# Two graph layers on eight cores: part of each column's cells loaded inside the next row, sums in the order of loads, and another rule for choosing slots

## The chip, the cores and the metric

The kernel runs on all 8 cores of one Trainium2 chip, one program for all, each core with its own data. The metric is the device time in microseconds of the slowest core. A profiled execution gives each core's span, from its first instruction to its last, and one trace per core.

## The reference

```python
h = jnp.maximum(_layernorm(x), 0.0)          # x: 4096 x 128, f32
a = adj + jnp.eye(n)                         # adj: 4096 x 4096, f32
d = jax.lax.rsqrt(jnp.sum(a, axis=1))
x = x + d[:, None] * a * d[None, :] @ (h @ L0_weight) + L0_bias
h = jnp.maximum(_layernorm(x), 0.0)
msg = h @ L1_W + L1_B
sens = jnp.exp(-(1.0 / adj - 1.0) ** 2 / (2.0 * 0.25))
x = x + jnp.where(adj < 1.0, sens, 0.0) @ msg
```

## The kernel before

A core owns 512 rows of the output. The first layer is needed whole by everyone (the second layer reads all 4096 nodes), so each core computes all of it: the whole matrix of 64 MB passes through each core once, and a part of it twice.

**Cells.** The 3584 rows that a core doesn't own are cut into 14 row pairs of 256 (`STEPS`), and the 4096 columns into 16 column pairs of 256 (`PAIRS`). A cell (r, g) is row pair r by column pair g, 256 KB. The own 512 rows are eight pieces of 1 MB (`adj_own`), which stay on the chip, since the second layer needs them. `store` has 89 slots of one cell; the own pieces lie in its first 32 slots, four for each piece, which hold ordinary cells until the piece is loaded.

**Steps.** The product of a cell (r, g) needs the degrees of the nodes of column pair g, and these are the sums of whole matrix rows, so of row pair g. TensorE works through steps s = 0 to 13. In step s it multiplies all cells of column pair s, seven times one pair of row pairs (j = 0 to 6, row pairs 2j and 2j+1; called a pair below), each into its own PSUM bank. The degree of s+1 is a small set of matmuls (L484) put into this order after the first `DEGREE_AT[s]` pairs; ScalarE then makes the scaled `support` of s+1 (L613 to L639), which TensorE waits for before step s+1. A pair is one matmul of 512 columns for each of two tiles (L502) if its two slots are in order and less than 32 apart, and two of 256 (L507) if they aren't. Each f32 matmul is two records in the trace, so a pair is four records of L502 or eight of L507. The own pieces' products (L521) stand ahead of the pairs of their step.

**Loads.** One queue, SyncE's, issues all matrix loads in the order of `order_of_loads`: row 0, and then for each s the row pair s+1 (its cells g = s to 15) and column pair s (its cells r = s+2 to 13). They are cut into groups of up to four cells. A queue entry waits until its slots are free: `summed` when the former cell was needed only for the sum, `multiplied` when it was needed for a product. Own pieces are queued behind the row and column of their `OWN_LOAD` step, and each waits for its four slots (L423, with the waits at L366 and L367). What is queued behind waits too.

**Cells loaded twice.** `AGAIN` gives, for a column pair, how many of its rows are dropped after their sum and loaded again ahead of their product.

**Sums.** VectorE sums each cell: rows into `row_part` (L761 to L789), then folded to `row_sum` (L794, L799), columns into `col_sum` (L811, L814, L817), own pieces into `own_sum` (L846). It takes the loads of row s and column s-1 in the order in which they are numbered. `add_own_products` adds a finished group of own products to `own_acc` and frees their bank; its place is after the row (`ACC_EARLY`) or after the own sums. The degree's matmuls wait for that addition (`own_out`).

**Second layer's weights.** The own pieces are turned into edge weights, two tiles at a time: a mask on VectorE (L824), four operations on ScalarE (L650 to L655), a product on VectorE (L830), one more on ScalarE (L659). `EDGE_TILES` says at which step how many tiles are masked; the later operations follow one, two and three steps behind. Times from 15 on lie in the tail.

**The tail.** After the degrees of the own rows (L478), `finish` adds column pairs 14 and 15 and the residual for each of eight slabs, and the second layer's norm, projection and product follow in a pipeline.

**The planner.** `place` gives each load its slots. It keeps a clock of loads, sums and products with the constants `CELL_TIME` to `TOKENS_END`. `best_slots` looks for slots at a constant stride. Its first key is the wait that it reckons plus a price for a stride over 1 (`SPREAD`); the others are how long the slots would be free otherwise and a price for pairs that lie apart (`APART`). A load of several cells is cut if its price is over `AT_ONCE`. `fits` lets a cell lie in an own piece's slots only if its last product comes ahead of the degree of that piece's `OWN_LOAD` step.

Of the kernel before, what the change touches and what calls it, by code (L numbers as in the profile page):

```python
# [38 lines left out]
SLOTS = 89  # L39
# [17 lines left out]

AGAIN = {11: 2, 12: 1, 13: 9, STEPS: STEPS, STEPS + 1: STEPS}  # L60
OWN_LOAD = [7, 7, 9, 10, 10, 11, 11, 13]
EDGE_TILES = {8: 2, 9: 6, 10: 2, 11: 2, 12: 4, 13: 4, 14: 2, 17: 4, 18: 4, 19: 2}
EDGES_FROM = min(EDGE_TILES)
DEGREE_AT = [2, 3, 4, 5, 6, 4, 3, 3, 4, 5, 2, 4, 4, 4]
OWN_AT = 0
OWN_LATE = 0
CONSTS_AT = 9
ACC_EARLY = (7, 9, 10, 11, 12,)
OWN_PRODUCT = [max(s + OWN_LATE, min(2 * p + 2, STEPS)) for p, s in enumerate(OWN_LOAD)]

CELL_TIME, PRODUCT_TIME, SUM_TIME, DEGREE_TIME, SCALE_TIME = 0.839, 2.288, 0.861, 3.181, 4.524
DMA_START, PE_START, TOKENS_END = 8.0, 40.053, 21.45
APART = 14.301
SPREAD, AT_ONCE = 0.869, 0.027


class Load:
# [9 lines left out]
def order_of_loads():  # L87

    def groups(kind, line, first, end):
        cells = [(line, n) if kind == "row" else (n, line) for n in range(first, end)]  # L90
        return [Load(kind, cells[a:a + GROUP]) for a in range(0, len(cells), GROUP)]

    loads = groups("row", 0, 0, PAIRS)
    for s in range(STEPS):
        if s + 1 < STEPS:
            loads += groups("row", s + 1, s, PAIRS) + groups("column", s, s + 2, STEPS)
        if s + 2 in AGAIN and s + 2 < STEPS:
            loads += groups("again", s + 2, 0, AGAIN[s + 2])
    for r in range(0, max(AGAIN.values()), GROUP):
        for g in range(STEPS, PAIRS):  # L100
            loads += groups("again", g, r, min(r + GROUP, AGAIN[g]))
    return loads
# [23 lines left out]
def dropped(cell):  # L126

    return cell[0] < AGAIN.get(cell[1], 0)


def place():

    wanted, work = order_of_loads(), order_of_products()
    load_of, row_end = {}, {}
    for n, load in enumerate(wanted):
        load_of.update((c, n) for c in load.cells)
        if load.kind == "row":
            row_end[load.cells[0][0]] = n  # L140
    used_up, degree_at, items = {}, {}, []
    for item in work:
        if item[0] == "degree":
            degree_at[item[1]] = sum(x[0] == "cells" for x in items)
        if item[0] == "cells":
            used_up.update(((r, item[1]), sum(x[0] == "cells" for x in items)) for r in item[2])
        items.append(item)

    own_from = [degree_at[s] for s in OWN_LOAD]
    own_after = [row_end[s] for s in OWN_LOAD]  # L150

    slot_of, loads = {}, []
    use = [-1] * SLOTS
    holder = [None] * SLOTS
    per_piece = OWN_SLOTS // PIECES
    done, product_end, turn = [], [], 0
    sum_end = []
    clock = {"dma": DMA_START, "dve": PE_START, "pe": PE_START, "support": PE_START}

    def run_products():  # L160

        nonlocal turn
        while turn < len(work):
            item = work[turn]
            if item[0] == "degree":
                last = row_end[min(item[1], STEPS - 1)]
                if last >= len(done):
                    return
                clock["pe"] = max(clock["pe"], done[last][1]) + DEGREE_TIME
                clock["support"] = clock["pe"] + SCALE_TIME  # L170
            elif item[0] == "own":
                clock["pe"] += OWN_PRODUCT.count(item[1]) * PIECE_K * PRODUCT_TIME / STEP_T
            else:
                last = max(load_of[r, item[1]] for r in item[2])
                if last >= len(done):
                    return
                started = max(clock["pe"], done[last][0], clock["support"] if item[2][0] == 0 else 0)
                clock["pe"] = started + PRODUCT_TIME * len(item[2]) / STEP_T
                product_end.append(clock["pe"])
            turn += 1  # L180

    def free_until(slot):

        if slot < OWN_SLOTS:
            return own_from[slot // per_piece]
        if EDGE0 <= slot < XB0:
            return degree_at[EDGES_FROM]
        return degree_at[STEPS - 1] if XB0 <= slot < XB0 + XB else len(used_up)

    def fits(cell, slot, n, held):  # L190

        if not held:
            if slot < OWN_SLOTS:
                return n <= own_after[slot // per_piece]
            if EDGE0 <= slot < XB0:
                return n <= row_end[EDGES_FROM]
            return not XB0 <= slot < XB0 + XB or n <= row_end[STEPS - 1]
        if used_up[cell] >= free_until(slot):
            return False

        return cell[1] < STEPS or slot >= XB0 + XB or MSG0 + max(cell[0] // 2 - 3, 0) <= slot < EDGE0

    def apart(cell, slot):

        other = slot_of.get((cell[0] ^ 1, cell[1]))
        return other is not None and not 0 < (slot - other) * (1 if cell[0] % 2 else -1) < 32

    def best_slots(cells, kind, n):
        best = None
        held = [kind == "again" or not dropped(c) for c in cells]  # L210
        ends = [used_up[c] if h else 0 for c, h in zip(cells, held)]
        for stride in range(1, 32):
            for a in range(SLOTS - stride * (len(cells) - 1)):
                slots = [a + stride * i for i in range(len(cells))]
                if not all(fits(c, x, n, h) for c, x, h in zip(cells, slots, held)):
                    continue
                last = max(use[x] for x in slots)
                if last >= len(product_end):
                    continue
                free = max([product_end[last] if last >= 0 else TOKENS_END if max(slots) >= XT0 else 0]  # L220
                           + [sum_end[holder[x]] for x in slots if holder[x] is not None])
                wait = max(free - clock["dma"], 0)
                spare = sum(free_until(x) - e for x, e in zip(slots, ends))
                spare += APART * sum(apart((r, g), x) for (r, g), x, h in zip(cells, slots, held) if h)
                apart_cost = SPREAD * len(cells) if stride > 1 and len(cells) > 1 else 0
                cost = (wait + apart_cost, wait, spare, max((holder[x] if holder[x] is not None else -1) for x in slots), stride, a)
                if best is None or cost < best[0]:
                    best = (cost, slots)
            if len(cells) == 1:
                break  # L230
        return best

    for n, load in enumerate(wanted):
        cells = load.cells
        while cells:
            options = {m: best_slots(cells[:m], load.kind, n) for m in range(len(cells), 0, -1)}
            options = {m: x for m, x in options.items() if x}
            if not options:
                raise ValueError(f"no slot for {load.kind} {cells[0]}")
            count = next((m for m, x in options.items() if x[0][0] <= AT_ONCE), max(options))  # L240
            cost, slots = options[count]
            part = Load(load.kind, cells[:count])
            part.slots = slots
            part.after = max(use[x] for x in slots) + 1
            part.over = max((holder[x] for x in slots if holder[x] is not None), default=-1)
            part.over_tokens = any(holder[x] is None and x >= XT0 for x in slots)
            loads.append(part)
            clock["dma"] += cost[1] + CELL_TIME * count
            if load.kind != "again":
                clock["dve"] = max(clock["dve"], clock["dma"]) + SUM_TIME * count  # L250
            sum_end.append(clock["dve"])
            for c, x in zip(part.cells, part.slots):
                slot_of[c], holder[x] = x, len(loads) - 1
                use[x] = used_up[c] if load.kind == "again" or not dropped(c) else -1
            cells = cells[count:]
        done.append((clock["dma"], clock["dve"]))
        run_products()
    return loads, work, slot_of, [n + 1 for n in use], holder
# [709 lines left out]
```

## Time and profile before

| | us |
|---|---|
| median of 3 runs | 364.92 (363.42 to 366.16) |
| profiled execution | 364.87 |
| its span, slowest core (core 0) | 363.3 |
| spans of the 8 cores | 356.7 to 363.3 |
| TensorE busy, core 0 | 325.8 (90%) |
| VectorE busy | 237.1 (65%) |
| ScalarE busy | 157.1 (43%) |
| moved by DMA | 82.61 MB |

The device time lies 1.57 us over the span of the slowest core. Busy shares are means over a first stretch in which the cells come in and a tail in which almost none do, so they don't name the bound by themselves.

### The profile page before, as it was taken

How to read it: one execution, taken by the hardware profiler on the slowest of the kernel's cores; microseconds unless marked ns; L12 is line 12 of the kernel's file. 1: busy time of each engine (PE TensorE's matmuls, PEld its weight loads, DVE VectorE, ACT ScalarE, POOL GpSimd, SP SyncE). 2: the span in 40 equal slices, each digit the busy share in tenths (PEclk: the TensorE clock that was granted, in tenths of full speed). 3: DMA queues.
4: the chain of work that ended last, by engine and by line, in shares of the span. 5: the costliest groups of instructions: out<-in, count | busy, mean ns of one | idle time of the engine just before them, and what ended most of it. 6: DMA issues, size and time to landing. Idle time of an engine off the chain costs nothing.

```text
span 363.3 us, 4676 instructions; the slowest of 8 cores (356.7 to 363.3 us)
## 1 busy us (share of the span) xinstructions
PE 325.8 (90%) x1136; PEld 194.0 (53%) x1136; DVE 237.1 (65%) x375; ACT 157.1 (43%) x359; POOL 13.6 (4%) x20
## 2 busy tenths in 40 slices
PE   5993892969699799999999979999998999999996
PEld 2883531534265366646556447567554676655642
DVE  0398948778788887559998379895333685644430
ACT  3244210303021312303070976393879959899200
POOL 1000000000000000000000000000050222000000
PEclk9998796998989989999999988999999999999999
DMA  7999999999999999999992989816994111000000
GB/s 174 331 344 345 328 342 336 346 335 340 336 334 343 320 316 333 296 312 322 292 247 69 268 274 289 268 61 204 287 350 172 60 58 29 2 1 1 2 0 29
DMA packets 23081, 82.61 MB, mean 227 GB/s; under 512 B 2448, under 2 KB 2960, under 8 KB 17936
## 3 DMA queue, kind: packets, MB, share of 16 engines
q1 hardware_dynamic: 22048, 81.27, 69.7%
q10 hardware_dynamic: 1008, 1.05, 1.0%
q8 instruction: 10, 0.16, 0.2%
q14 instruction: 15, 0.12, 0.1%
HBM read 82.05 MB, written 0.26 MB: 227 GB/s over the span
## 4 chain that ended last, share of the span: by engine, by line
PE 53%; DMA 29%; DVE 8%; issue 4%; ACT 2%; SPq 2%; DVEq 0%; ACTq 0%
DMA store<-adj_cells 28%; PE bank L502 18%; PE bank L507 11%; PE bank L576 8%; DVE row_part L768 3%; PE bank L521 3%; PE bank L567 2%; PE bank L553 2%; PE bank L547 2%; PE bank L559 2%; PE bank L441 2%; SPq L419 2%; PE bank L453 1%; DVE own_sum L846 1%; DVE col_sum L814 1%
## 5 line engine op out<-in xcount | busy, mean ns | idle before, releaser
L502 PE MATMUL bank<-store,support 128*128 128x512 f32 x308 | 145.3, 614 | 14.0 <-DMA store<-adj_cells 11.1
L502 PEld LDWEIGHTS bank<-store,support 128*128 128x128 f32 x308 | 59.3, 197 | 77.2 <-issue 76.1
L507 PE MATMUL bank<-store,support 128*128 128x256 f32 x280 | 72.0, 407 | 8.7 <-ACT support L639 5.1
L507 PEld LDWEIGHTS bank<-store,support 128*128 128x128 f32 x280 | 56.6, 205 | 26.4 <-issue 19.1
L613 ACT ACTIVATE degree<-bank 128x2 f32<-128x2 f32 (+1 forms) x15 | 2.6, 172 | 135.8 <-PE bank L484 134.1
L768 DVE TENSOR_TENSOR row_part<-row_part,store 128x1024 f32<-128x1024 f32 x37 | 45.3, 1224 | 15.4 <-DMA store<-adj_cells 12.7
L830 DVE TENSOR_TENSOR store<-store 128x1024 f32<-128x1024 f32 x16 | 19.3, 1223 | 17.5 <-ACT store L655 17.3
L521 PE MATMUL bank<-store,support 128*128 128x512 f32 x64 | 28.5, 593 | 1.5 <-ACT support L639 1.5
L576 PE MATMUL bank<-store 128*128 128x512 f32 x64 | 28.5, 592 | 0.0
L846 DVE TENSOR_TENSOR own_sum<-own_sum,store 128x512 f32<-128x512 f32 x30 | 20.7, 691 | 6.3 <-DMA store<-adj_own 3.6
L817 DVE TENSOR_TENSOR col_sum<-col_sum,store 128x256 f32<-128x256 f32 (+3 forms) x32 | 22.7, 709 | 3.3
L724 POOL TENSOR_TENSOR store<-store,bias 128x512 f32<-128x512 f32 x8 | 12.3, 1544 | 293.9 <-DMA store<-x_tiles 293.9
L814 DVE TENSOR_TENSOR col_sum<-col_sum,store 128x256 f32<-128x256 f32 (+3 forms) x32 | 22.4, 701 | 0.0
L521 PEld LDWEIGHTS bank<-store,support 128*128 128x128 f32 x64 | 12.1, 190 | 16.7 <-issue 16.7
L824 DVE SCALAR_TENSOR_TENSOR store<-store 128x1024 f32<-128x1024 f32 x16 | 20.1, 1285 | 0.0
L650 ACT ACTIVATE store<-store 128x1024 f32<-128x1024 f32 x16 | 16.8, 1047 | 6.5 <-DVE store L830 3.2
L576 PEld LDWEIGHTS bank<-store 128*128 128x128 f32 x64 | 11.8, 190 | 12.9 <-issue 12.9
L778 DVE TENSOR_TENSOR row_part<-row_part,store 128x512 f32<-128x512 f32 x24 | 16.6, 692 | 2.9 <-DMA store<-adj_cells 0.8
L653 ACT ACTIVATE store<-store,tiny 128x1024 f32<-128x1024 f32 x16 | 18.1, 1133 | 0.0
L655 ACT ACTIVATE store<-store 128x1024 f32<-128x1024 f32 x16 | 16.9, 1057 | 1.5
L651 ACT ACTIVATE store<-store 128x1024 f32<-128x1024 f32 x16 | 16.6, 1040 | 0.0
L659 ACT ACTIVATE store<-store 128x1024 f32<-128x1024 f32 x16 | 16.1, 1044 | 0.0
(80 smaller groups left out, 292.6 us busy)
## 6 DMA issues: line engine op xcount, KB each, us to landing
store<-adj_cells SPq DMA_DIRECT2D x33, 1024.0 KB, 28.1
store<-adj_cells SPq DMA_DIRECT2D x59, 256.0 KB, 12.4
store<-adj_cells SPq DMA_DIRECT2D x23, 512.0 KB, 12.3
store<-adj_own SPq DMA_DIRECT2D x8, 1024.0 KB, 7.5
store<-adj_cells SPq DMA_DIRECT2D x9, 768.0 KB, 22.0
store<-x_turned SPq DMA_DIRECT2D x8, 256.0 KB, 6.2
store<-x_tiles SPq DMA_DIRECT2D x5, 256.0 KB, 2.5
store<-x_tiles ACTq DMA_DIRECT2D x3, 256.0 KB, 10.3
```

The lines of the kernel that those rows point to most:

```text
L502: last = pe.matmul(bank[j][:, :].rearrange("p (h w) -> p h w", w=W), support[:, k, :], cut, start=first, stop=False, skip_group_check=True)
L507: last = pe.matmul(bank[j][:, half], support[:, k, :], store[:, slot, a, :], start=first and n == 0, stop=False, skip_group_check=True)
L521: last = pe.matmul(bank[OTHER][:, :], support[:, k, :], own[:, k, :], start=k == pieces[0] * PIECE_K, stop=k == (pieces[-1] + 1) * PIECE_K ...
L576: last = pe.matmul(bank[0][:, :], message[:, k, :], own[:, k, :], start=k == 0, stop=k == TILES - 1)
L653: act.activation(t, t, ACT.Ln, bias=tiny[:, :]).then_inc(edge_log, 1)
L655: act.activation(t, t, ACT.Exp, scale=-1.0).then_inc(inverted, 1)
L768: add = dve.tensor_tensor(pair, pair, c[:, at:at + 2], ALU.add)
L814: dve.tensor_tensor(out, out, c[:, :, 0, :], ALU.add).then_inc(col_added, 1)
L817: dve.tensor_tensor(out, out, c[:, :, 1, :], ALU.add).then_inc(summed, 1)
L824: dve.scalar_tensor_tensor(edge_tiles(q), edge_tiles(q), 1.0, edge_tiles(q), ALU.is_lt, ALU.mult).then_inc(masked, 1)
L830: dve.tensor_tensor(edge_tiles(q), edge_tiles(q), recip[q % RECIPS], ALU.mult).then_inc(divided, 1)
L846: dve.tensor_tensor(own_sum[:, :], own_sum[:, :], own[:, k, :], ALU.add).then_inc(own_summed, 1)
```

## The change

- `HEADS`: for each step s, `(at, count)`. The first `count` cells of column s are loaded behind the first `at` groups of row s+1, ahead of the rest of that row. The rest of the column follows the row as before.
- VectorE's loop isn't edited: it takes loads as they are numbered, so the head of a column is now summed in the middle of the row.
- `AGAIN`: seven cells of column pair 13 are loaded twice, besides those of 14 and 15. Before, it was two of 11, one of 12 and nine of 13.
- `OWN_LOAD`: the second own piece is loaded at step 8 (was 7), the fifth at 11 (was 10). By `OWN_PRODUCT` their products move to steps 8 and 11 too.
- `DEGREE_AT`, `EDGE_TILES`, `ACC_EARLY` and the planner's constants get other values.
- `best_slots` works on ratings made once for each cell and slot, and stops at strides that can't be cheaper. Of its keys the youngest holder of the slots is gone.

```diff
-AGAIN = {11: 2, 12: 1, 13: 9, STEPS: STEPS, STEPS + 1: STEPS}
-OWN_LOAD = [7, 7, 9, 10, 10, 11, 11, 13]
-EDGE_TILES = {8: 2, 9: 6, 10: 2, 11: 2, 12: 4, 13: 4, 14: 2, 17: 4, 18: 4, 19: 2}
+AGAIN = {13: 7, STEPS: STEPS, STEPS + 1: STEPS}
+OWN_LOAD = [7, 8, 9, 10, 11, 11, 11, 13]
+EDGE_TILES = {8: 2, 9: 2, 10: 6, 11: 4, 12: 2, 13: 4, 15: 2, 16: 2, 17: 2, 18: 4, 19: 2}
-DEGREE_AT = [2, 3, 4, 5, 6, 4, 3, 3, 4, 5, 2, 4, 4, 4]
+DEGREE_AT = [1, 3, 6, 5, 4, 4, 4, 5, 6, 4, 2, 3, 4, 1]
+HEADS = [(1, 4), (1, 2), (3, 1), (4, 0), (1, 3), (4, 2), (4, 0), (3, 0), (4, 2), (2, 4), (2, 2), (3, 1), (4, 1), (4, 0)]
-ACC_EARLY = (7, 9, 10, 11, 12,)
+ACC_EARLY = (6, 7, 8, 9, 10, 11,)
-CELL_TIME, PRODUCT_TIME, SUM_TIME, DEGREE_TIME, SCALE_TIME = 0.839, 2.288, 0.861, 3.181, 4.524
-DMA_START, PE_START, TOKENS_END = 8.0, 40.053, 21.45
-APART = 14.301
-SPREAD, AT_ONCE = 0.869, 0.027
+CELL_TIME, PRODUCT_TIME, SUM_TIME, DEGREE_TIME, SCALE_TIME = 0.835, 1.636, 0.783, 3.835, 1.257
+DMA_START, PE_START, TOKENS_END = 8.101, 33.115, 27.027
+APART = 10.874
+SPREAD, AT_ONCE = 0.575, 0.011
@@ order_of_loads
-            loads += groups("row", s + 1, s, PAIRS) + groups("column", s, s + 2, STEPS)
+            row, (at, count) = groups("row", s + 1, s, PAIRS), HEADS[s]
+            head = min(s + 2 + count, STEPS)
+            loads += row[:at] + groups("column", s, s + 2, head) + row[at:] + groups("column", s, head, STEPS)
@@ place
+    def free_at(slot):
+        last = use[slot]
+        product = product_end[last] if last >= 0 else TOKENS_END if slot >= XT0 else 0
+        return product if holder[slot] is None else max(product, sum_end[holder[slot]])
+    def rated(cell, kind, n):
+        held = kind == "again" or not dropped(cell)
+        end = used_up[cell] if held else 0
+        return [None if use[x] >= len(product_end) or not fits(cell, x, n, held) else
+                free_until(x) - end + (APART if held and apart(cell, x) else 0) for x in range(SLOTS)]
@@ best_slots
-                cost = (wait + apart_cost, wait, spare, max((holder[x] if holder[x] is not None else -1) for x in slots), stride, a)
+                wait = max(max(free[x] for x in slots) - clock["dma"], 0)
+                cost = (wait + spread, sum(spare), stride, a)
```

## Rows read from the trace of the kernel before

**Rows 1.** Spans and granted TensorE clock of two cores.

```profile
core 0: 363.3 us, clock 0.958
...
core 3: 356.7 us, clock 0.967
```

**Rows 2.** Core 0 by stretch: length; busy PE, PEld, DVE, ACT, POOL; PEclk, DMA share, GB/s.

```profile
31.00:120.00 89.00, 67.95 (x182) 36.28 (x183) 70.41 (x80) 17.13 (x72) 0.00 (x0) 0.88 1.00 337
120.00:166.00 46.00, 43.16 (x137) 24.88 (x136) 33.22 (x52) 10.04 (x43) 0.00 (x0) 0.96 0.99 319
166.00:216.00 50.00, 46.53 (x140) 25.51 (x139) 38.69 (x55) 26.04 (x58) 0.00 (x0) 0.99 0.81 239
216.00:274.00 58.00, 56.48 (x187) 35.70 (x186) 38.21 (x50) 36.77 (x88) 5.44 (x3) 0.95 0.80 247
274.00:363.30 89.30, 85.92 (x352) 51.70 (x352) 42.01 (x123) 57.12 (x83) 6.87 (x5) 1.00 0.08 30
```

**Rows 3.** The chain that ended last, core 0: start, length, what.

```profile
189.91 3.43 PE bank L502 x8
193.34 3.47 PE bank L507 x16
```

**Rows 4.** Timeline of TensorE, core 0: start, length, line, count [idle before it and releaser].

```profile
61.17 5.36 PE L502 MATMUL bank<-store,support 128*128 128x512 f32 x8 [7.28 <-DMA store<-adj_cells]
...
80.85 5.37 PE L502 MATMUL bank<-store,support 128*128 128x512 f32 x8 [3.55 <-DMA store<-adj_cells]
...
121.19 0.50 PE L484 MATMUL bank<-ones,row_sum 128*128 128x1 f32 x4
...
125.82 5.37 PE L502 MATMUL bank<-store,support 128*128 128x512 f32 x8 [2.31 <-ACT support L639]
...
145.94 0.58 PE L484 MATMUL bank<-ones,row_sum 128*128 128x1 f32 x4 [0.53 <-DVE row_sum L799]
...
180.63 0.58 PE L484 MATMUL bank<-ones,row_sum 128*128 128x1 f32 x4 [0.89 <-DVE row_sum L799]
...
215.28 0.99 PE L484 MATMUL bank<-ones,row_sum 128*128 128x1 f32 x4 [2.58 <-DVE own_acc L884]
216.13 6.39 PE L507 MATMUL bank<-store,support 128*128 128x256 f32 x16
...
250.34 0.50 PE L484 MATMUL bank<-ones,row_sum 128*128 128x1 f32 x4
...
273.99 1.52 PE L521 MATMUL bank<-store,support 128*128 128x512 f32 x3 [1.52 <-ACT support L639]
```

**Rows 5.** Granted clock in five microseconds, core 0, columns as in Rows 2.

```profile
215.00:220.00 5.00, 4.72 (x13) 4.03 (x14) 4.48 (x7) 2.87 (x14) 0.00 (x0) 0.50 1.00 267
```

**Rows 6.** Timeline of VectorE, core 0, columns as in Rows 4.

```profile
116.34 0.43 DVE L799 TENSOR_TENSOR row_sum<-row_sum,col_sum 128x256 f32<-128x256 f32 x1 [0.17 <-DVE row_sum L794]
...
168.89 4.67 DVE L846 TENSOR_TENSOR own_sum<-own_sum,store 128x512 f32<-128x512 f32 x6
...
206.13 0.43 DVE L774 COPY row_part<-store 128x512 f32<-128x512 f32 x1 [4.95 <-DMA store<-adj_cells]
...
230.94 0.42 DVE L799 TENSOR_TENSOR row_sum<-row_sum,col_sum 128x256 f32<-128x256 f32 x1 [0.17 <-DVE row_sum L794]
...
244.92 0.42 DVE L799 TENSOR_TENSOR row_sum<-row_sum,col_sum 128x256 f32<-128x256 f32 x1 [0.17 <-DVE row_sum L794]
```

**Rows 7.** Timeline of SyncE's DMA issues, core 0: start, first to last, line, count.

```profile
184.84 12.37 SPq L423 DMA_DIRECT2D store<-adj_own  x2
197.35 4.92 SPq L419 DMA_DIRECT2D store<-adj_cells  x8
```

**Rows 8.** Timeline of TensorE on core 3, columns as in Rows 4.

```profile
211.50 0.56 PE L484 MATMUL bank<-ones,row_sum 128*128 128x1 f32 x4
```

**Rows 9.** Loads of one cell: in the whole span, then from 100 to 260.

```profile
store<-adj_cells SPq DMA_DIRECT2D x59, 256.0 KB, 12.4
...
store<-adj_cells SPq DMA_DIRECT2D x53, 256.0 KB, 11.4
```

More of the change, by code:

```diff
@@ L206, in apart @@
         return other is not None and not 0 < (slot - other) * (1 if cell[0] % 2 else -1) < 32
[L208 to L215, printed above, removed]
-                    continue
[L217 to L225, printed above, removed]
-                cost = (wait + apart_cost, wait, spare, max((holder[x] if holder[x] is not None else -1) for x in slots), stride, a)
@@ new lines, in best_slots @@
+    def best_slots(cells, ratings, free):
+        best, count = None, len(cells)
+        for stride in range(1, 32 if count > 1 else 2):
+            spread = SPREAD * count if stride > 1 else 0
+            if best is not None and best[0][0] <= spread:
+                break
+            for a in range(SLOTS - stride * (count - 1)):
+                slots = range(a, a + stride * (count - 1) + 1, stride)
+                spare = [rating[x] for rating, x in zip(ratings, slots)]
+                if None in spare:
+                    continue
+                wait = max(max(free[x] for x in slots) - clock["dma"], 0)
+                cost = (wait + spread, sum(spare), stride, a)
@@ L227, in best_slots @@
                 if best is None or cost < best[0]:
-                    best = (cost, slots)
-            if len(cells) == 1:
-                break
+                    best = (cost, list(slots), wait)
         return best
@@ L235, in place @@
         while cells:
-            options = {m: best_slots(cells[:m], load.kind, n) for m in range(len(cells), 0, -1)}
+            ratings, free = [rated(c, load.kind, n) for c in cells], [0 if use[x] >= len(product_end) else free_at(x) for x in range(SLOTS)]
+            options = {m: best_slots(cells[:m], ratings, free) for m in range(len(cells), 0, -1)}
             options = {m: x for m, x in options.items() if x}
@@ L240, in place @@
             count = next((m for m, x in options.items() if x[0][0] <= AT_ONCE), max(options))
-            cost, slots = options[count]
+            _, slots, wait = options[count]
             part = Load(load.kind, cells[:count])
@@ L247, in place @@
             loads.append(part)
-            clock["dma"] += cost[1] + CELL_TIME * count
+            clock["dma"] += wait + CELL_TIME * count
             if load.kind != "again":
```

## The prediction, made before the changed kernel ran

> **What bounds the kernel now.** I read the spans first, then the stretches, then TensorE's timeline with its waits, and last VectorE and SyncE around the waits. After 274 TensorE works 85.92 of 89.30 us at full clock while almost nothing is loaded: this tail is the same work in any order of loads, and its length is fixed [rows 2]. Between 31 and 120 the DMA share is 1.00 at 337 GB/s and TensorE idles 21 of 89 us; it waits for cells. Between 166 and 274 it is at most 3.5 us idle per stretch and the DMA has room (0.81, 0.80): there TensorE bounds, but for single waits [rows 2]. So a microsecond of TensorE's waiting or half clock ahead of the tail is a microsecond of the end, and the question is which waits go and which come.
>
> **The price of a pair.** Two pairs of L502 take 3.43 us, two pairs of L507 3.47 [rows 3]. A pair is 1.72 us in either form. How the new rule pairs slots costs TensorE nothing at full clock; placement matters only by when a slot is free. A group of own products (one piece) is as many columns as two pairs, 3.43 us. After a long wait the first work is at half clock: 6.39 us for what takes 3.47, with a granted clock of 0.50 in that stretch [rows 3 to 5]. A wait of 2.31 us is followed by 5.37 us for two pairs; one of 1.52 us isn't followed by slow records [rows 4]. So a wait of over 2 us costs 1.9 to 2.9 us more, one of 1.5 nothing.
>
> **Arrivals up to step 3.** Count cells in the order of loads, and eight more for `x_turned` in front. TensorE's waits end when (3,1), number 63, and (4,2), number 88, have come: at 61.17 and 80.85 [rows 4], so 0.787 us a cell. The heads move ends of rows: row 1 from 32 to 36, row 2 from 59 to 61, row 3 from 84 to 85, row 5 from 128 to 131. All others, and all ends of columns up to 9, keep their number: the total up to each step is the same.
> - Step 0: the degree of 1 comes after one pair instead of two, and its row ends 3.1 us later. TensorE will idle some 3 us more there. What hides it is the 7.28 us ahead of 61.17 [rows 4].
> - Step 1: (3,1) comes early, one pair (1.7) goes ahead; the next needs (5,1), now number 65, at 62.7. One pair at half clock from 62.7 ends where two from 61.17 ended, at 66. Nothing gained.
> - Step 2: (5,2) becomes number 89, 0.8 us later, and the degree of 3 comes after six pairs instead of four, so that one pair (1.7) covers the 4.63 us from a degree to its support (121.19 to 125.82 [rows 4]). TensorE waits nearly 3 us there, but before it waited for (5,3), number 111, in step 3, and that cell keeps its time (98.9). Zero again, 1 us either way.
>
> **Step 4.** Before, six pairs and then the degree of 5: one pair under 4.63 us, a wait of 2.31 and 1.9 at half clock [rows 4]. Now four pairs, the degree, three pairs (5.2) over the support. But row 5 ends three cells later, and VectorE sums three column cells in between: its sum was ready at 116.8 [rows 6] and now is at some 119, while TensorE is there at 117. What was a wait for the support is a wait for the sum of up to 2 us. Gain 1 to 3 us, to be capped next.
>
> **Up to the degree of 7.** Row 7 ends at number 164 in both orders, and its sum was what TensorE waited for at 145.94, 0.53 us [rows 4]. So the degree of 7 stays at about 146 whatever was won. It is now taken after four pairs of step 6 instead of three: **1.7 us** stay (0 if step 4 ends at half clock).
>
> **Degrees of 8 and 9.** Only one own piece lies in front of row 8 instead of two: 4 cells' time, 3.1 us earlier. VectorE's own sums for that step fall from seven additions to three; an addition is 0.78 us (4.67/6 [rows 6]). TensorE: from 146.3 three pairs, one own group, five pairs (degree of 8 at 163.7), two pairs, own group 8, six pairs: the degree of 9 at 181.3. Row 9's sum loses two delays and is there. The 0.89 us of 180.63 go [rows 4]: **0.9 us**.
>
> **The degree of 11.** Before, TensorE waited 2.58 us, the degree's matmuls took 0.99 instead of 0.35 to 0.5, and the 16 records behind 6.39 instead of 3.47 [rows 3, 4]: together 6.1 us. The reason stands in three rows: SyncE stood from 184.84 to 197.2 at the own pieces of step 10, the second of which waited for its slots; only then did row 11 go out (197.35), and VectorE waited for it 4.95 us until 206.13 [rows 6, 7]. Core 3, which takes this degree at 211.50 without a wait, has the shortest span, 6.6 us under core 0 [rows 1, 8]. After the change one piece less stands in front of row 11, and three second loads fewer. SyncE has to wait only for the fourth piece, and row 11 should be summed 8 to 12 us earlier, at 202 to 206. TensorE gets there sooner too, at 206, since an own group (3.4) has moved behind it and 2.6 us were won. **6.1 us** saved, if row 11 holds.
>
> **The degrees of 12 and 13.** Here the moved piece comes back. Three pieces, 12 cells' time or 9.4 us, go out at about 206, then five cells of row 12 (3.9), then the latency and the last sums: ready at 223 to 224. TensorE is there at 223.6 (five pairs, own group, three pairs). Then VectorE has twelve own additions in front of row 13 instead of eight: between the sums of 12 and 13 it took 14.0 us (230.94 to 244.92 [rows 6]); with four additions (3.1) and one edge operation more, 18.3. TensorE needs 17.6 from degree to degree (0.35, eight pairs, one own group). So the degree of 13 is waited for 1 to 3 us: **minus 2.0**, too short for much half clock. Both own group 11 and own group 12 add an `own_acc` addition, of which one lies on that path.
>
> **From the degree of 13 on** nothing has moved but edge tiles: the degree at 250.34 and the end at 363.3 are 113.0 us apart, and the 1.52 us of 273.99 stay, since the last support is made the same way [rows 1, 4]. Two tiles' weights more fall into the tail: ScalarE is busy 57 of 89 us there, so it has cover; without it, some 5 us would show.
>
> **The sum.** 1.7 + 0.9 + 6.1 - 2.0 = 6.7 us. The profiled execution took 364.87, 0.05 under the median: 358.2. Five second loads fewer (1.3 MB, 3.9 us of DMA) are worth nothing of their own, as the DMA has room there.
>
> **The rivals.**
> - **No new waits.** If rows 12 and 13 are summed in time and step 4 pays in full, 2 us come back, and up to 2 more if larger groups shorten the sums of row 7: 354 to 356. Against: TensorE's new intervals equal VectorE's within 1 us. Chance 0.14.
> - **The wait at 11 stays.** The slots, not the queue's order, may hold row 11 back: five cells more stay in the store, and TensorE arrives sooner, so that the row must gain 9 us to do good. Then the change doesn't do what it seems to: only 1.7 + 0.9 and part of the 6.1 are left, 360.5 to 364. For: the DMA was at 0.81 in that stretch because slots were full. Chance 0.19.
> - **Slower: row 12 late.** With three pieces in front, each waiting for slots that may be in use until the degree of 11, row 12 goes out last; if its own slots are free only in step 11, it is summed at about 231, TensorE waits 7 us, then pays 2.9 at half clock, and row 13, 18.3 behind, adds 2. With the 8.7 saved that is 367 or so. It decides from 6.7 us of lateness on. Chance 0.11.
> - **Small loads.** The heads and their rests make groups of one to three cells. 53 of the 59 single-cell loads were issued from 100 on [rows 9], and the rate was 337 GB/s before 120 and 319 behind it [rows 2]; 5.6% on the 100 cells from 61 us to row 7 is 4.4 us, so 362 to 363. For the split groups alone it is 0.6. Chance 0.05. The Trainium skill (DMA: Bandwidth & Descriptors, Bandwidth) wants transfers batched to 1 MiB or more for 75% of peak, which speaks against the heads. The rows above bear it out weakly, since waits for slots are in the second figure as well.
>
> **How the numbers follow.** The forecast has 0.51, own range 356 to 361. A measurement of this kernel can tell about 1% from no change, so faster is under 361.3, slower over 368.6 and within 1% between. Faster gets nearly all of the forecast, the first rival and a quarter of the second: 0.70. Slower is the rare end of the third, and anything not thought of: 0.08. The range that leaves out 2 in 10: 353.5 to 365.
>
> **What would show it.** In the new trace: degree of 2 at 66, of 7 at 146 with one pair more in front; no wait at the degree of 11, at about 206, and row 11 issued before 190; three own pieces in one row behind it; waits of 0 to 3 us at 12 and 13; 113 us from the degree of 13 to the end. It is wrong if the degree of 7 isn't near 146 (placement changed the loads' rate), if a wait of over 2 us stands at 11 or 12, or if the tail isn't 113 us.

## The result: 0.5% faster, where 1.8% was forecast

| | before | after |
|---|---|---|
| median | 365.31 us (20 runs) | 363.76 us (20 runs) |
| ratio of the runs | | 0.9953 (95%: 0.9935 to 0.9971) |
| profiled spans of the 8 cores | 356.7 to 363.3 | 354.5 to 362.1 |

It is faster, but by 1.6 us in place of 6.7. The spans of the changed kernel, of the same kinds as [rows 1]:

```profile
core 4: 362.1 us, clock 0.948
core 5: 354.5 us, clock 0.966
```

TensorE on core 4, the slowest, answers to [rows 4]. The degree's line is L494 now, pairs are L512 and L517:

```profile
121.03 0.58 PE L494 MATMUL bank<-ones,row_sum 128*128 128x1 f32 x4 [2.13 <-DVE row_sum L809]
...
148.40 0.58 PE L494 MATMUL bank<-ones,row_sum 128*128 128x1 f32 x4 [0.85 <-DVE row_sum L809]
...
183.79 0.50 PE L494 MATMUL bank<-ones,row_sum 128*128 128x1 f32 x4
...
209.36 0.58 PE L494 MATMUL bank<-ones,row_sum 128*128 128x1 f32 x4 [0.46 <-DVE own_acc L894]
...
229.51 0.58 PE L494 MATMUL bank<-ones,row_sum 128*128 128x1 f32 x4 [2.25 <-DVE own_acc L894]
229.95 3.65 PE L512 MATMUL bank<-store,support 128*128 128x512 f32 x4
233.44 1.89 PE L517 MATMUL bank<-store,support 128*128 128x256 f32 x8
...
248.91 0.50 PE L494 MATMUL bank<-ones,row_sum 128*128 128x1 f32 x4
```

The wait of 2.58 us at the degree of 11 is 0.46 here. In its place stands one of 2.25 at the degree of 12, and the pair behind it takes 3.65 us, where the next one takes 1.89. Core 5, the fastest, has neither and takes the degree of 13 at 241.32, 7.6 us sooner. From there to the end both need 113.2 us.

What holds row 12 is in SyncE's queue, core 4, to be read against [rows 7], and in what the queue waited for between 190 and 215:

```profile
191.23 0.33 SPq L433 DMA_DIRECT2D store<-adj_own  x1
191.75 5.40 SPq L429 DMA_DIRECT2D store<-adj_cells  x5
206.54 1.28 SPq L433 DMA_DIRECT2D store<-adj_own  x3
208.03 22.52 SPq L429 DMA_DIRECT2D store<-adj_cells  x15
```

```profile
SPq L376 <- DVE row_part L778: 9.3, 1, 9.3
SPq L376 <- DVE row_part L788: 6.7, 1, 6.7
```

Row 11 goes out at 191.75, 5.6 us sooner than before. Even so it left late: the wait of 6.7 us is the one of the fourth own piece, which ended at 191.23. The plan has (10,15), a cell needed only for its sum, in slot 12, which is that piece's, so the queue stood for VectorE's sum of row 10. Then the queue stands for 9.3 us at the fifth own piece (piece 4, as the plan counts from 0), and its releaser is no longer TensorE but VectorE's sum of row 11: L376 is the wait for the semaphore `summed` in `wait_slots`. The planner had put (11,14) and (11,15), cells needed only for their sum, into slots 16 and 17, which are piece 4's. So this piece, two more behind it and row 12 can go only after VectorE is through with the row that has just been loaded. VectorE, same core:

```profile
203.07 0.68 DVE L774 COPY row_part<-store 128x1024 f32<-128x1024 f32 x1
203.86 2.56 DVE L778 TENSOR_TENSOR row_part<-row_part,store 128x1024 f32<-128x1024 f32 x2
...
222.95 0.43 DVE L784 COPY row_part<-store 128x512 f32<-128x512 f32 x1 [5.82 <-DMA store<-adj_cells]
...
228.13 0.42 DVE L809 TENSOR_TENSOR row_sum<-row_sum,col_sum 128x256 f32<-128x256 f32 x1 [0.17 <-DVE row_sum L804]
...
231.87 7.86 DVE L856 TENSOR_TENSOR own_sum<-own_sum,store 128x512 f32<-128x512 f32 x10 [0.46 <-DVE own_sum L856]
...
247.37 0.43 DVE L809 TENSOR_TENSOR row_sum<-row_sum,col_sum 128x256 f32<-128x256 f32 x1 [0.17 <-DVE row_sum L804]
```

It begins row 11 at 203.07 without having waited for it, then idles 5.82 us for row 12. Twelve own additions stand between the sums of 12 and 13, 19.2 us apart.

**The account.** Start of a degree's matmuls, mean of the eight cores, and how much more TensorE has done by then (a pair 1.72 us, an own group 3.43; against before, one pair more by the degree of 7, two by 9, none by 11 but an own group less, one pair less by 12, and the same work by 13):

| degree of | before | after | gain so far | forecast (by its times for core 0) |
|---|---|---|---|---|
| 7 | 145.9 | 146.7 | 0.9 | 1.7 |
| 9 | 180.3 | 182.1 | 1.6 | 2.6 |
| 11 | 214.4 | 207.9 | 3.1 | 5.9 |
| 12 | 231.8 | 227.0 | 3.1 | 9.1 |
| 13 | 247.7 | 245.9 | 1.8 | 7.1 |
| end | 360.7 | 359.1 | 1.6 | 6.7 |

### The profile page after: what moved, and what is told of

The parts are those of the page before. It is cut to its first block, busy times and chain, and to the rows that moved or that the text cites. A ratio compares the mean times of both kernels' runs of the same rounds, so it can differ in the third digit from the quotient of the medians.

```text
span 362.1 us, 4623 instructions; the slowest of 8 cores (354.5 to 362.1 us)
## 1 busy us (share of the span) xinstructions
PE 322.0 (89%) x1124; PEld 188.6 (52%) x1124; DVE 238.8 (66%) x370; ACT 156.9 (43%) x359; POOL 14.2 (4%) x20
## 4 chain that ended last, share of the span: by engine, by line
PE 41%; DMA 31%; DVE 11%; ACT 8%; issue 6%; SPq 3%; DVEq 0%; ACTq 0%
DMA store<-adj_cells 31%; PE bank L512 18%; PE bank L586 7%; PE bank L517 6%; PE bank L531 4%; DVE row_part L778 3%; DVE store L834 2%; SPq L429 2%; ACT store L663 2%; DVE row_part L788 2%; ACT store L660 1%; PE bank L577 1%; DVE row_part L799 1%; PE bank L494 1%; PE bank L563 1%
## 5 line engine op out<-in xcount | busy, mean ns | idle before, releaser
L512 PE MATMUL bank<-store,support 128*128 128x512 f32 x320 | 151.3, 616 | 4.3 <-ACT support L649 2.9
L512 PEld LDWEIGHTS bank<-store,support 128*128 128x128 f32 x320 | 61.7, 197 | 71.6 <-issue 70.6
L517 PE MATMUL bank<-store,support 128*128 128x256 f32 x256 | 63.7, 397 | 11.0 <-DMA store<-adj_cells 6.3
L517 PEld LDWEIGHTS bank<-store,support 128*128 128x128 f32 x256 | 50.4, 199 | 28.1 <-issue 22.2
L778 DVE TENSOR_TENSOR row_part<-row_part,store 128x1024 f32<-128x1024 f32 x42 | 51.4, 1225 | 20.0 <-DMA store<-adj_cells 17.7
L531 PE MATMUL bank<-store,support 128*128 128x512 f32 x64 | 28.8, 593 | 1.5 <-ACT support L649 1.5
L840 DVE TENSOR_TENSOR store<-store 128x1024 f32<-128x1024 f32 x16 | 19.2, 1221 | 12.3 <-ACT store L665 12.3
L827 DVE TENSOR_TENSOR col_sum<-col_sum,store 128x256 f32<-128x256 f32 (+3 forms) x30 | 22.4, 745 | 3.1
L494 PE MATMUL bank<-ones,row_sum 128*128 128x1 f32 x56 | 8.4, 253 | 15.5 <-DVE var L904 4.5
L531 PEld LDWEIGHTS bank<-store,support 128*128 128x128 f32 x64 | 12.1, 190 | 16.7 <-issue 16.7
L660 ACT ACTIVATE store<-store 128x1024 f32<-128x1024 f32 x16 | 16.8, 1049 | 9.1 <-DVE store L840 6.9
L494 PEld LDWEIGHTS bank<-ones,row_sum 128*128 128x128 f32 x56 | 8.7, 209 | 21.2 <-issue 21.0
L665 ACT ACTIVATE store<-store 128x1024 f32<-128x1024 f32 x16 | 16.9, 1057 | 1.5
L661 ACT ACTIVATE store<-store 128x1024 f32<-128x1024 f32 x16 | 16.7, 1041 | 0.0
```

The source lines that it names most:

```text
L494: last = pe.matmul(bank[DEG_BANK][:, k:k + 1], row_sum[:, s % 2][:, tile_cols(t)], ones[:, 0:1], start=True, stop=True)
L512: last = pe.matmul(bank[j][:, :].rearrange("p (h w) -> p h w", w=W), support[:, k, :], cut, start=first, stop=False, skip_group_check=True)
L517: last = pe.matmul(bank[j][:, half], support[:, k, :], store[:, slot, a, :], start=first and n == 0, stop=False, skip_group_check=True)
L531: last = pe.matmul(bank[OTHER][:, :], support[:, k, :], own[:, k, :], start=k == pieces[0] * PIECE_K, stop=k == (pieces[-1] + 1) * PIECE_K ...
L660: act.activation(t, edge_tiles(q), ACT.Square).then_inc(edge_squared, 1)
L778: add = dve.tensor_tensor(pair, pair, c[:, at:at + 2], ALU.add)
```

## Experiments

All ratios are to the kernel before, measured on the same chip as each run; brackets are 95%. "Mean wait" is TensorE's idle time in front of a degree, mean of eight cores.

**ban11: keep the own slots of steps 11 and 13 free of the row just ahead.** Up to the load of (11,12) and (11,13) its plan is that of the changed kernel.

```diff
-    own_after = [row_end[s] for s in OWN_LOAD]
+    own_after = [row_end[s - (s >= 11)] for s in OWN_LOAD]
```

> Baseline is the changed kernel; the one edit: for the own pieces of steps 11 and 13, a cell that is needed only for its sum may not be put into their slots during the row just ahead of them. The plan is the same up to the load of (11,12) and (11,13). Theory S (slots): in the changed kernel own piece 4 holds the cells (11,14) and (11,15), so SyncE stands until VectorE has summed row 11, and the three pieces and row 12 behind them go out 4 to 5 us too late. By S pieces 4 and 5 go out at 199 to 203, row 12's first sum begins by 217 on the slow cores, no wait over 1 us at the degree of 12, slowest span 356 to 359, ratio to before 0.980 to 0.988. Rival V (volume): what delays row 12 is 3 MB in front of it while all cores load at once, and piece 6 is bound to TensorE's step 10 at 206 anyway. By V row 12 comes at the same 222 and the ratio stays 0.993 to 0.997.

Measured: **0.9846** [0.9817, 0.9876], spans 354.3 to 358.3. SyncE and TensorE on its slowest core:

```profile
199.08 7.20 SPq L433 DMA_DIRECT2D store<-adj_own  x3
206.47 13.05 SPq L429 DMA_DIRECT2D store<-adj_cells  x15
```

```profile
209.13 0.58 PE L494 MATMUL bank<-ones,row_sum 128*128 128x1 f32 x4 [1.55 <-DVE own_acc L894]
226.85 0.50 PE L494 MATMUL bank<-ones,row_sum 128*128 128x1 f32 x4
245.06 0.58 PE L494 MATMUL bank<-ones,row_sum 128*128 128x1 f32 x4 [0.41 <-DVE own_acc L894]
```

VectorE's last sum of row 12 there:

```profile
224.10 0.43 DVE L809 TENSOR_TENSOR row_sum<-row_sum,col_sum 128x256 f32<-128x256 f32 x1 [0.17 <-DVE row_sum L804]
```

Two pieces go out from 199.08 on; row 12's cells still leave only at 206.47, behind the last piece, but with 2 MB less in front of them they are summed at 224.10 instead of 228.13. The degree of 12 is waited for on no core; from 11 to 12 it is 17.7 us on all of them. The order and the volume of the loads are those of the changed kernel, so rival V falls, and theory S holds for what the changed kernel lost behind the degree of 11. One of its signs was a little off: row 12's first sum begins at 216.9 to 218.4 on the four slowest cores, not by 217.

**ban_all: the same for all own pieces.** `row_end[s - 1]` for every s.

> The same rule for all own pieces: no sum-only cell of the row just ahead of an own piece in its slots. S also expects the idle DMA at 135 to 143 to go (piece 0 waits for the sum of row 7 in the changed kernel, 12 us of SyncE's time) and the pieces of steps 7, 8 and 10 to go out earlier; ratio 0.975 to 0.985, better than with steps 11 and 13 alone by up to 1 us. V: 0.993 to 0.997. Third possibility: other placements put waits elsewhere and it is slower than the edit for 11 and 13 alone.

Measured: **1.0348** [1.0309, 1.0387], the third possibility. Other cells took these slots: on core 0 the queue stands 33.8 us between 150 and 222 at own pieces for VectorE's sums of column cells (L376 <- L827). TensorE on core 0 now waits for own pieces themselves, which no theory had:

```profile
173.05 5.37 PE L531 MATMUL bank<-store,support 128*128 128x512 f32 x8 [3.67 <-DMA store<-adj_own]
...
196.06 6.18 PE L531 MATMUL bank<-store,support 128*128 128x512 f32 x8 [5.15 <-DMA store<-adj_own]
```

**p6_at_12: the seventh piece a step later.** `OWN_LOAD = [7, 8, 9, 10, 11, 11, 12, 13]`.

> Changed kernel with the seventh own piece loaded at step 12 instead of 11, so two pieces (not three) stand in front of row 12 and eight own additions (not twelve) in front of row 13. By V and by the prediction's own account of the degrees of 12 and 13: wait at 12 gone, wait at 13 gone (3.1 us less on VectorE), slowest span 356 to 358, ratio 0.978 to 0.986. By S: SyncE still stands for row 11's sum (piece 5 holds (11,14), (11,15)), pieces and row 12 go out at 206 still; row 12 gains one piece's time only, 3 us, which takes the wait at 12 nearly away too, but the degree of 11 and what is before it stays; ratio 0.985 to 0.992.

Measured: **1.0103** [1.0070, 1.0135]. Both theories missed: one number in `OWN_LOAD` gave other slots from the third load on; the mean wait at 11 is 2.6 us, own pieces come 2.69 us late at step 9, and from 120 to 260 the queue stands at own pieces 38.0 us for VectorE's sums and 33.1 us for TensorE. The run says nothing on S or V.

**nohead: no heads.** `HEADS = [(4, 0)] * 14`.

> Changed kernel without heads: each column is loaded behind the whole row, everything else as changed. The prediction's account: the heads give nothing in steps 1 and 2, and in step 4 they turn a wait for the support into one for the sum (row 5 ends three cells later). So without them the degree of 5 is ready at 117 and nothing is lost in steps 1 to 3: ratio within 0.5% of the changed kernel's 0.9953. Rival H: the heads are what gained the 1.5 us; without them 1.000 or more, with longer waits at (3,1) in step 1 and (4,2) in step 2.

Measured: **0.9941** [0.9921, 0.9961]. The wait at the degree of 5 (mean 1.7 us with heads) is gone, the degree is taken at 119.1 instead of 120.4, and the degree of 7 at 146.6 against 146.7. So in the changed kernel the heads are worth nothing, as forecast; rival H falls there.

**oldrule: best_slots as before, the rest changed.**

> Changed kernel with best_slots as it was before (its keys with the youngest holder), all constants new. In this plan own piece 3 no longer holds a cell of row 10, but pieces 5 and 6 hold (11,14) and (11,15), and piece 7 holds (12,14). If it is the holder's place that costs (theory S), the queue stands for row 11's sum as in the changed kernel: waits of 1 to 2.4 us at the degree of 12 on most cores, ratio 0.990 to 0.998. If the new rule by itself is what lost time, the ratio is 0.980 to 0.988.

Measured: **0.9974** [0.9945, 1.0002]. The wait moved to the degree of 11 (2.4 us mean, none at 12): own piece 3 is let out only at 195.38, when TensorE is through with a product of step 9. Behind it the queue does stand 9.7 us for row 11's sum, as theory S says, but TensorE comes 2.6 us later and finds row 12 summed. So neither account fits exactly. The new rule by itself lost nothing (0.9953 with it).

**ban11_nohead: both.**

> Both edits that were tried singly: no sum-only cells of rows 11 and 13 in the slots of the own pieces right behind them, and no heads. If the heads are worth nothing and the slots are worth 1.1%: ratio 0.980 to 0.986, the slowest span 354 to 358. If the heads are needed once the later wait is gone (rival H): 0.990 or more. The sums of the first steps end with no wait at the degree of 5.

Measured: **0.9886** [0.9845, 0.9926], spans 354.6 to 359.1. No wait at the degree of 5, as expected, but the ratio lies between the two that were expected, just outside ban11's interval; the intervals overlap, so this run alone doesn't say whether the heads are worth something once the wait at 12 is gone.

**p4_at_10 and b_p4_at_11: what made the wait at the degree of 11.** The first takes the changed kernel and puts the fifth piece back in front of row 11; the second makes that move alone in the kernel before.

```diff
-OWN_LOAD = [7, 8, 9, 10, 11, 11, 11, 13]
+OWN_LOAD = [7, 8, 9, 10, 10, 11, 11, 13]
```

> Changed kernel with the fifth own piece back at step 10. The prediction's account of the degree of 11: this piece in front of row 11 is what made TensorE wait. In this plan its slots are used up by step 7, so the queue needn't stand for it; only its 1 MB is in front. Account 1 (its place in the queue): row 11 comes 3 us later, a wait of 2 to 5 us at the degree of 11 again, since TensorE arrives 3.4 us later too but the row is summed late; then two pieces and eight additions at 12 and 13, waits there gone; ratio 0.990 to 1.000. Account 2 (its slots' release was the cause before): no wait over 1 us at 11 and none at 12 or 13; ratio 0.978 to 0.988.

```diff
-OWN_LOAD = [7, 7, 9, 10, 10, 11, 11, 13]
+OWN_LOAD = [7, 7, 9, 10, 11, 11, 11, 13]
```

> The kernel before with one edit, the fifth own piece at step 11. If that move alone is what the prediction says, the wait and the half clock at the degree of 11 are gone (6 us), and the same new waits as in the changed kernel stand at 12 and 13, since in this plan too pieces 4 and 5 hold (11,14) and (11,15): ratio 0.988 to 0.998. If the move needs the rest of the change: the wait at 11 stays, 0.998 to 1.01.

Measured: **0.9947** [0.9914, 0.9980] and **1.0243** [1.0202, 1.0283]. p4_at_10 has the small wait at 11 of account 2 and the time of account 1, since a wait of 1.1 us (mean) stands at 12: its pieces 5 and 6 hold (11,14) and (11,15), and the queue stands 12.4 us for row 11's sum. b_p4_at_11 is slower than either account had it. SyncE on the slowest core, first of p4_at_10, then of b_p4_at_11:

```profile
193.37 0.81 SPq L433 DMA_DIRECT2D store<-adj_own  x2
194.37 2.39 SPq L429 DMA_DIRECT2D store<-adj_cells  x4
```

```profile
200.95 0.33 SPq L423 DMA_DIRECT2D store<-adj_own  x1
201.42 5.60 SPq L419 DMA_DIRECT2D store<-adj_cells  x8
```

TensorE reaches the degree of 11 at the same time in three kernels (mean start less mean wait): 212.3 before, 211.8 in p4_at_10, 212.2 in b_p4_at_11. Row 11 leaves at 197.35 [rows 7], 194.37 and 201.42 on the slowest cores, and at 197.0, 193.0 and 199.5 in the mean of the eight. The mean waits are 2.1, 0.2 and 4.2 us. With two pieces in front and an early release there is hardly a wait; with one and a late release it doubles. So the wait goes with the time at which row 11 leaves, not with the number of pieces in front. p4_at_10 has the changed kernel's plan up to the loads of row 10; in b_p4_at_11 the slots differ from those of the kernel before from the third load on.

**b_early10, b_early10_keep, b_early10_keep10_11: the same cure in the kernel before.** The slots of step 10's pieces must be used up by the degree of 9; then also kept from row 10; then also those of 11 and 13 from theirs.

```diff
-    own_from = [degree_at[s] for s in OWN_LOAD]
-    own_after = [row_end[s] for s in OWN_LOAD]
+    own_from = [degree_at[s - (s == 10)] for s in OWN_LOAD]      # all three
+    own_after = [row_end[s - (s == 10)] for s in OWN_LOAD]       # _keep; s >= 10 in keep10_11
```

> The kernel before with one edit: the slots of the two own pieces of step 10 must be used up by the degree of 9, not of 10. No load or piece changes its place in the order. In this plan piece 4 is free after step 8's first pair (before: after step 9's fourth), but both pieces' slots end with cells of row 10, so the queue waits for that row's sum (192.3 in the trace of before) instead of for TensorE (197.2). Theory R (release of the slots, not the number of pieces, made the wait at the degree of 11): the queue goes on at about 193, row 11 is summed by 210, wait at 11 under 1 us and no half clock on all cores, ratio 0.982 to 0.990. Theory N (the piece's place in the queue, as the prediction has it): nothing changes at 11, ratio 0.997 to 1.003.

> The kernel before; slots of the two own pieces of step 10 used up by the degree of 9 and kept from sum-only cells of row 10 as well. Same order of loads, same steps of all pieces. With the first of the two edits alone the queue stood until 197.2 all the same, now for row 10's sum. Theory R (the queue's standing at an own piece makes the wait at the degree of 11): the queue passes the pieces by 190, row 11 goes out 5 us earlier or more, mean wait at 11 falls from 2.1 to under 0.5, no half clock behind it, ratio 0.984 to 0.994. Theory N (two pieces in front of row 11): waits at 11 and ratio as before, 0.997 to 1.005.

> The same with the own slots of steps 11 and 13 kept from their rows too, as in the best version so far, but in the kernel before: no heads, old rule, old constants, old steps. If the release of own slots is nearly all there is to win in either kernel, ratio 0.982 to 0.990, as good as the best version (0.985). If the rest of the change is worth something beside it: 0.990 to 0.997.

Measured: **1.0053** [1.0032, 1.0074], **1.0064** [1.0036, 1.0093], **1.0065** [1.0039, 1.0092]: each about half a per cent slower, a little above what theory N gave the first two and well above what was expected of the third. In the first the pieces left until 197.3 all the same, for VectorE's sum of row 10. In the second the queue passes both pieces by 186.1 and then stands at the cells of row 11; core 0, its queue and what it waited for from 150 to 222:

```profile
185.03 1.08 SPq L423 DMA_DIRECT2D store<-adj_own  x2
186.26 18.87 SPq L419 DMA_DIRECT2D store<-adj_cells  x9
```

```profile
SPq L402 <- DVE row_part L778: 8.0, 1, 8.0
```

Here (11,11) has the slot of (10,15), a sum-only cell of row 10. The wait changed its place in the queue and not its kind: mean wait at 11 2.1 before, 1.6, 1.8 and 1.2. Theories R and N are not told apart by these three (R's condition, row 11 out early, wasn't met), and no version of the kernel before without that wait was found.

**p4_10_ban11, ban11_edge, ban11_nohead_edge: towards a better version.** The second and third mask four tiles at step 9 and four at step 10, instead of two and six.

> Changed kernel with the fifth own piece at step 10 and own slots kept from rows 11 and 13. With the piece at 10 alone the wait at 11 was nearly nil (0.2 us mean) and the ones at 12 (1.1) came from the wait for row 11's sum. By S the one at 12 goes and this is the least queueing of all: ratio 0.980 to 0.986. If the move to 11 is worth something by itself (the piece's product covers a support), it is slower than the version with the piece at 11: 0.987 to 0.992.

> The version with own slots kept from rows 11 and 13, and one pair of tiles masked at step 9 instead of step 10, so VectorE has 1.15 us less in front of row 11's sum and ScalarE 4.1 us less behind it. On half of the cores the degree of 11 is still waited for by 0.6 to 1.6 us because that sum comes last on VectorE. If VectorE's order of work is the cause: these waits fall by 1 us on all cores, ratio 0.980 to 0.984. If those cores are late because of their loads: no change, 0.9846 within the interval.

> All three: no heads, own slots kept from rows 11 and 13, the mask moved from step 10 to 9. Heads are worth nothing so far (0.9941 without against 0.9953), so the same as ban11_edge within its interval, 0.979 to 0.986.

Measured: **0.9879** [0.9862, 0.9896], **0.9858** [0.9843, 0.9874] and **0.9882** [0.9864, 0.9900]. The moved mask takes nothing off the wait at 11 (mean 0.9 against 0.8 in ban11), so this part of VectorE's edge work isn't its cause. On core 2 of ban11_edge VectorE still goes from an edge product straight to row 11's sum, at 202.41, so what makes that sum late stays open. With piece 4 at step 10 the wait at 12 is still 0.5 us; moving it to 11 may be worth a few tenths of a per cent. ban11_nohead_edge misses what was expected of it: it is slower than ban11_edge on the same chip (median 362.18 us against 360.96), and ban11_nohead lay above ban11 too. With own slots kept free, the heads may be worth 0.2 to 0.4%, and that isn't settled. ban11 stays the best, though not told apart from ban11_edge: 360.46 us against 365.81 before, and 1.1% under the changed kernel (0.9846/0.9953).

## Why the prediction was wrong, step by step

- **Where the bound is: right.** The tail is 113.2 us from the degree of 13 in the changed kernel too, and the waits that the heads bring in the first stretch cost nothing by the degree of 7, as nohead shows. That the five second loads fewer are worth nothing wasn't tested.
- **Steps 0 to 3: right.** The degree of 2 was forecast at 66 and comes at 65.5 (mean), although the wait at the degree of 1 is 4.0 us instead of 0.2 ("some 3 us more"). The degree of 4, with as much work in front, comes at 106.9 instead of 106.5.
- **Step 4: right in kind.** A wait for the sum (mean 1.7 us) in place of that for the support; nohead removes it. The gain, put at 1 to 3 us, is 0.9: from 0.4 behind at the degree of 4 to 0.5 ahead at the degree of 6, which comes at 133.7 instead of 134.2 with as much work in front.
- **Up to the degree of 7: the term was 1.7 and measures 0.9.** It is taken at 146.7 instead of 145.9. The pair more in front is there as forecast (1.7), less these 0.8. Why row 7 comes 0.8 us later wasn't isolated: the number of cells in front is the same, and without heads it is the same 146.6, so it is no effect of the heads.
- **Degrees of 8 and 9: right,** another 0.7 where 0.9 was put.
- **The degree of 11: right that the wait shrinks, wrong in size and cause.** The step was "6.1 us saved, if row 11 holds". It was priced on the slowest core, and too high even there. TensorE before, core 0 and then core 3:

```profile
234.40 0.50 PE L484 MATMUL bank<-ones,row_sum 128*128 128x1 f32 x4
...
236.56 3.62 PE L507 MATMUL bank<-store,support 128*128 128x256 f32 x16
```

```profile
227.72 0.58 PE L484 MATMUL bank<-ones,row_sum 128*128 128x1 f32 x4
```

From the degree of 11 to that of 12 core 0 takes 19.1 us [rows 4] and core 3, without a wait, 16.2 [rows 8]: 2.9 us of half clock in all, where the prediction added up 3.5, in part because it set 6.39 of the timeline against 3.47 of the chain; the timeline has 3.62 for such sixteen records at full clock. With the wait of 2.58 that is 5.5 us on core 0. The mean core waited 2.1 us and took 17.4 to the degree of 12, 1.2 over core 3: 3.3 us were there to be won. And row 11 was to be summed at 202 to 206; on five cores it is done at 207.4 to 208.4, and 0.8 us of mean wait stay. Row 11 was to leave before 190, and on these five cores it left at 190.8 to 191.8, behind the wait of the fourth piece for row 10's sum; what that wait alone costs wasn't isolated. The cause was "a piece less in front": p4_at_10 and b_p4_at_11 show that the wait goes with the time at which row 11 leaves, which came from other slots, not from the moved piece. (Of the "three second loads fewer" in front of row 11 only two stood there; the one of column pair 12 stood behind it.)
- **The degrees of 12 and 13: the step that failed most.** Minus 2.0 was put, and from 11 to 13 the changed kernel needs 38.8 to 39.6 us on the five slow cores against 35.3 on core 5: minus 3.5 to 4.3. The waits at 12 of 2.39, 2.14 and 2.25 us on cores 1, 3 and 4 are one of the prediction's own signs of being wrong. The pieces' time, 206, was right by accident. Prediction and rivals looked for slots in use by products; what held the queue was `summed`, for sum-only cells of the row just loaded, in the slots of the piece next in line. ban11 gives 2.4 us of mean span back (359.1 to 356.7) by that alone. Of the rest, row 12 was to be ready at 223 to 224; on core 4 its first sum begins only at 222.95 and its last at 228.13, and VectorE needed 19.2 us between the sums, not 18.3.
- **The rivals.** The third (row 12 late) had the place and the half clock, but a price three times too high (7, 2.9 and 2 us, against about 4 in all) and slots in use by products as the reason. The second had the loss at 11 instead of 12; the measured time lies in its range of 360.5 to 364, but by luck, since the wait at 11 did shrink. Its thought that slots hold the queue back was the nearest to the cause. Small loads: 57 single cells now against 59 [rows 9], 336 GB/s on core 4 from 31 to 120 against 337 [rows 2]; the Trainium skill's rule (DMA: Bandwidth & Descriptors, Bandwidth) on transfers of 1 MiB decided nothing, since the mix of sizes hardly changed.
- **Where the 1.6 us come from** is only known by exclusion: without the heads, with the old rule for slots, or with the fifth piece back at step 10 the time is that of the changed kernel within the intervals. `DEGREE_AT`, `AGAIN`, `EDGE_TILES`, `ACC_EARLY`, the second piece's move and the planner's constants weren't tried singly.

## What to carry to other kernels

In a queue that issues in order, a slot that falls free late delays not only its own load but everything queued behind it: ask for every wait in the queue which engine releases it and how much stands behind. A buffer that was filled last for a short use is a bad place for the transfer that goes next, even if it is free on paper. When the metric is the slowest core, price a stall on several cores: here the one at the degree of 11 cost 5.5 us on the slowest core and 3.3 on the mean core. When it shrinks, another core and another stall may become the slowest.

## What the runs showed of the hardware

**In this program the cores whose queue is released first load faster.** The three pieces and row 12 left core 5 from 202.47 on, core 0 from 205.85 and core 4 from 206.54. Core 5, then core 4, then core 0, four microseconds each (columns as in [rows 2]):

```profile
206.00:210.00 4.00, 4.00 (x18) 2.80 (x17) 3.58 (x7) 2.65 (x12) 0.00 (x0) 1.00 1.01 418
```

```profile
206.00:210.00 4.00, 3.54 (x12) 1.62 (x11) 3.45 (x8) 0.00 (x0) 0.00 (x0) 1.00 0.31 80
```

```profile
210.00:214.00 4.00, 4.00 (x12) 2.78 (x11) 3.69 (x6) 3.26 (x13) 0.00 (x0) 0.72 0.96 270
```

From 206 to 210 the three cores released first (5, 7 and 2) move 418 to 420 GB/s, while cores 4, 6 and 3 move 80 to 143; from 210 to 214, when all load, no core moves more than 354. Core 5's queue, released 3.4 us before core 0's, had row 12 at VectorE 8.2 us earlier (213.57 against 221.82). So a small delay of one core grows, and the spans of one program on equal work lie 7.6 us apart. The Trainium skill (DMA: Bandwidth & Descriptors, Bandwidth) says that its rates up to 425 GB/s are for a core alone and that two cores on one HBM share it; 418 while a neighbour hardly loads and 354 at most when all do agree with it. Which cores share one isn't shown by a run here, and that sharing is the cause was not tested.

**A wait of about 2 us doesn't always cost half clock.** In the changed kernel the wait at the degree of 5 was 2.57 us on core 2 and the degree of 6 came 12.7 us behind; on core 6 it was 1.64 us and the degree of 6 came 14.3 behind, without any wait there. Core 2, then core 6 (columns as in [rows 2]):

```profile
120.00:125.00 5.00, 4.60 (x15) 2.65 (x16) 4.51 (x6) 3.33 (x14) 0.00 (x0) 1.00 0.98 343
```

```profile
120.00:125.00 5.00, 4.49 (x10) 2.22 (x11) 4.62 (x6) 3.26 (x14) 0.00 (x0) 0.66 0.97 333
```

The granted clock stays at its upper level on the first and is 0.66 in the mean on the second. At the degree of 12 it is the same: a wait of 2.39 us on core 1 is followed by a pair of 1.96 us, one of 2.25 on core 4 by one of 3.65. So the length of the wait alone doesn't tell which, and the rule of the prediction (over 2 us costs, 1.5 doesn't) doesn't hold from core to core.
